# SyncE fetches the rows of six tiles one by one, with addresses from registers, and the histogram's overlay moves ten tiles down

### Which function is being tuned?

```python
h = jnp.maximum(_layernorm(x, axis=-1), 0.0)
# _L0_gnn_ref with row = src, col = dst
deg = jax.ops.segment_sum(ones, row, num_segments=n)
deg_inv = jnp.where(deg > 0, jax.lax.rsqrt(jnp.maximum(deg, 1.0)), 0.0)
norm = deg_inv[row] * deg_inv[col]
h_j = x[col]
c_e = comps[edge_type]
hj_b = c_e[:, :, None] * h_j[:, None, :]
msg = jnp.einsum('ebd,bdf->ef', hj_b, bases)
msg = msg * alpha[edge_type] * norm[:, None]
out = jax.ops.segment_sum(msg, row, num_segments=n)
# result
x + out
```

### What was edited?

Tiles 186 to 191 are no longer gathered by GpSimd. SyncE loads their `dst` as six rows of 128 numbers, reads four of these at a time into registers, and issues for each a DMA of one row of x (512 bytes): four rows behind each copy from copy 6 on, and the others when the copies are issued. GpSimd's gathers go by their number n among the 190 remaining tiles. ScalarE's statistics stop at group 46 until step 40, and all the groups left are due in that step. The histogram's overlay ends at tile 186 rather than 196, so the first gather that waits for the histogram is that of tile 105 and no longer of tile 115.

```diff
+    ROW_TILES = range(186, 192)
+    ROW_STEP = 40
+    ROW_LOAD = 4
+    POOL_TILES = [t for t in range(TILES) if t not in ROW_TILES]
     def gathers_until(t):
-        return min(TILES, FIRST_GATHERS + t // 2)
+        return min(len(POOL_TILES), FIRST_GATHERS + t // 2)
...
     def stats_until(step):
-        return min(STATS_BEFORE + 2 * (step + 1), gathers_until(sums_until(step - 1)) // GROUP)
+        if step >= ROW_STEP:
+            return GROUPS
+        return min(STATS_BEFORE + 2 * (step + 1), gathers_until(sums_until(step - 1)) // GROUP, ROW_TILES[0] // GROUP)
...
-        EARLY_TILE = TILES - -(-early // D)
+        EARLY_TILE = ROW_TILES[0] - -(-early // D)
...
+        row_idx = sb("row_idx", [len(ROW_TILES), P], I32)
...
+            sp.dma_start(row_idx[:], dst[ROW_TILES[0] * P:(ROW_TILES[-1] + 1) * P].rearrange("(t p) -> t p", p=P)) \
+                .then_inc(row_idx_loaded, 16)
+            def fetch_rows(a, b):
+                for r in range(a, b, ROW_LOAD):
+                    q, p = divmod(r, P)
+                    t = ROW_TILES[q]
+                    _, nodes = nc.values_load_multi_w_load_instructions(
+                        row_idx[q:q + 1, p:p + ROW_LOAD], engines=[mybir.EngineType.SP], min_val=0, max_val=N - 1,
+                        skip_runtime_bounds_check_because="an edge's end is a node, and the DMA checks its address")
+                    for i, node in enumerate(nodes):
+                        sp.dma_start(row(t)[p + i:p + i + 1, :], x[bass.ds(node, 1), :]) \
+                            .then_inc(row_fetched[t // GROUP - ROW_TILES[0] // GROUP], 16)
+            fetched = 0
             for i in range(FIRST_COPIES, COPIES):
                 copy(sp, i)
+                if i == FIRST_COPIES + COPY_RING:
+                    sp.wait_ge(row_idx_loaded, 16)
+                if i >= FIRST_COPIES + COPY_RING:
+                    fetch_rows(fetched, fetched + ROW_LOAD)
+                    fetched += ROW_LOAD
+            fetch_rows(fetched, len(ROW_TILES) * P)
...
-            def pace(t):
+            def pace(n):
...
-            def gather(t):
+            def gather(n):
+                t = POOL_TILES[n]
                 g = t // GROUP
-                pace(t)
+                pace(n)
...
             def row_sums(g):
-                act.wait_ge(row_gathered[g], 16 * GROUP)
+                fetched = sum(t in ROW_TILES for t in range(g * GROUP, (g + 1) * GROUP))
+                if fetched < GROUP:
+                    act.wait_ge(row_gathered[g], 16 * (GROUP - fetched))
+                if fetched > 0:
+                    act.wait_ge(row_fetched[g - ROW_TILES[0] // GROUP], 16 * P * fetched)
```

More of the change, by code:

```diff
@@ L82, in build @@
     HIST_GATHERS, FIRST_GATHERS = 56, 120
+    ROW_TILES = range(186, 192)
+    ROW_STEP = 40
+    ROW_LOAD = 4
+    POOL_TILES = [t for t in range(TILES) if t not in ROW_TILES]
+    assert ROW_TILES[-1] < E // P
     def gathers_until(t):
-        return min(TILES, FIRST_GATHERS + t // 2)
+        return min(len(POOL_TILES), FIRST_GATHERS + t // 2)
     def sums_until(step):
@@ L146, in build @@
         type_hot = part(TW, BF16).rearrange("p (b e) -> p b e", b=2)
-        assert at[0] <= TILES * D
+        assert at[0] <= ROW_TILES[0] * D
         def row(t):
@@ L228, in build @@
         beat_ended = sem("beat_ended")
+        row_idx_loaded = sem("row_idx_loaded")
+        row_fetched = [sem(f"row_fetched{g}") for g in sorted({t // GROUP for t in ROW_TILES})]
         type_row_loaded = [sem(f"type_row_loaded{b}") for b in range(TYPE_RING)]
@@ L350, in _ @@
             beats = [0]
-            def pace(t):
-                if 0 < t < HIST_GATHERS:
-                    pool.wait_ge(hot_used, t * TILES // HIST_GATHERS)
-                elif HIST_GATHERS <= t < FIRST_GATHERS:
+            def pace(n):
+                if 0 < n < HIST_GATHERS:
+                    pool.wait_ge(hot_used, n * TILES // HIST_GATHERS)
+                elif HIST_GATHERS <= n < FIRST_GATHERS:
                     for _ in range(2):
@@ L372, in _ @@
             pool.wait_ge(idx_ready, 1)
-            for t in range(FIRST_GATHERS):
-                gather(t)
+            for n in range(FIRST_GATHERS):
+                gather(n)
             gathered = FIRST_GATHERS
```

### Where does the old version spend its time?

The page is one execution under the profiler, slowest core; times in us unless marked ns, Lnnn a source line. Parts: engine busy times, 40 slices in busy tenths (PEclk is TensorE's granted clock), DMA queues, the critical chain, the costliest instruction groups (busy, mean ns, idle before and its releaser), DMA issues.

```text
span 721.2 us, 13608 instructions
## 1 busy us (share of the span) xinstructions
PE 562.8 (78%) x3922; PEld 399.7 (55%) x3922; DVE 593.3 (82%) x2624; ACT 364.7 (51%) x1494; POOL 562.7 (78%) x532
## 2 busy tenths in 40 slices
PE   4999996666667888567799879977888888889940
PEld 3766665444455665345566656655666566655620
DVE  7999999468768798656999999989999989997820
ACT  0345354545444888335556545664555565546620
POOL 3888888777778878878788878877888878776885
PEclk9999999789897999877999999999999999999975
DMA  8899999989984546344544554454545545444332
GB/s 278 274 344 322 348 324 325 344 294 315 312 297 68 97 85 121 52 77 65 110 69 88 91 107 84 86 96 91 85 96 96 99 80 98 80 60 85 33 34 25
DMA packets 56573, 108.88 MB, mean 151 GB/s; under 512 B 9339, under 2 KB 48264, under 8 KB 55684
## 3 DMA queue, kind: packets, MB, share of 16 engines
q0 software_dynamic: 34496, 25.72, 26.9%
q1 hardware_dynamic: 4688, 50.95, 19.1%
q10 hardware_dynamic: 17316, 31.36, 14.2%
HBM read 94.89 MB, written 64.61 MB: 221 GB/s over the span
## 4 chain that ended last, share of the span: by engine, by line
DVE 45%; PE 21%; issue 10%; DMA 9%; ACT 7%; POOL 7%; ACTq 1%; SPq 0%; POOLq 0%; DVEq 0%
DVE masked L477 9%; PE pst L737 8%; DVE part_sum L514 8%; PE pst L756 8%; DVE turned_hot L471 6%; DVE rows L454 6%; POOL out_dram L389 6%; DVE same L533 4%; DVE rows L455 4%; DVE rows L514 4%; DMA out_dram<-rows,scatter_idx 3%; DMA edge_row<-edge_rows 2%; ACT part_sum L646 2%; PE pst L764 2%; PE pst L766 2%
## 5 line engine op out<-in xcount | busy, mean ns | idle before, releaser
L389 POOL DMA_INDIRECT out_dram<-rows,scatter_idx x196 | 313.2, 1598 | 78.3 <-issue 46.4
L368 POOL DMA_INDIRECT rows<-in_x_dram,dst_i x196 | 226.4, 1155 | 68.9 <-issue 27.7
L737 PE MATMUL pst<-table_bits,turned_hot 128*128 128x198 f16 x1568 | 176.1, 260 | 72.1 <-DVE masked L477 53.5
L756 PE MATMUL pst<-bases_sb,h_turned 128*128 128x512 f32 x392 | 212.8, 626 | 0.0
L737 PEld LDWEIGHTS pst<-table_bits,turned_hot 128*128 128x128 f16 x1568 | 141.9, 102 | 100.1 <-issue 50.2
L514 DVE SCALAR_TENSOR_TENSOR part_sum<-pst,coef,part_sum 128x128 f32<-128x128 f32 x392 | 115.6, 344 | 77.3 <-ACT part_sum L646 65.3
L646 ACT ACTIVATE part_sum<-pst,coef 128x128 f32<-128x128 f32 x196 | 71.1, 363 | 167.1 <-PE pst L756 129.1
L764 PEld LDWEIGHTS pst<-rows,same 128*128 128x128 f32 x392 | 72.3, 196 | 149.0 <-issue 121.6
L477 DVE SCALAR_TENSOR_TENSOR masked<-iota_h,lo,pst 128x198 f32<-128x198 f16 x392 | 141.8, 416 | 10.9 <-PE pst L737 7.9
L764 PE MATMUL pst<-rows,same 128*128 128x128 f32 x392 | 81.0, 289 | 43.1 <-ACT rows L653 38.3
L591 ACT ACTIVATE scratch<-rows 128x128 f32<-128x128 f32 x196 | 57.9, 299 | 73.1 <-DMA rows<-in_x_dram,dst_i 72.7
(11 more groups left out here) (72 smaller groups left out, 438.5 us busy)
## 6 DMA issues: line engine op xcount, KB each, us to landing
out_dram<-in_x_dram SPq DMA_DIRECT2D x46, 1000.0 KB
src_row<-src_rows ACTq DMA_DIRECT2D x25, 512.0 KB
edge_row<-edge_rows ACTq DMA_DIRECT2D x44, 256.0 KB
out_dram<-in_x_dram ACTq DMA_DIRECT2D x4, 1000.0 KB
rows<-in_x_dram,dst_i POOLq DMA_INDIRECT x196
out_dram<-rows,scatter_idx POOLq DMA_INDIRECT x196
rows<-edge_rows ACTq DMA_DIRECT2D x10, 175.0 KB
edge_row<-edge_rows SPq DMA_DIRECT2D x5, 256.0 KB
```

The source lines that it names most:

```text
L368: pool.indirect_dma_start(row(t), None, x, bass.IndirectOffsetOnAxis(ap=dst_i[:, t:t + 1], axis=0)) \
L389: pool.indirect_dma_start(out, bass.IndirectOffsetOnAxis(ap=scatter_idx[:, t:t + 1], axis=0), row(t), None, compute_op=ALU.add) \
L737: last = pe.matmul(pst[:, LOOK + t % 2, k * LO:(k + 1) * LO], turned_hot[:, g % 2, c, k * W + j * P:k * W + (j + 1) * P], table[:, c * LO: ...
L756: pe.matmul(pst[:, PRODUCT + t % 4, :], h_turned[:, g % 2, j, :], bases_sb[:].rearrange("d b f -> d (b f)"), start=True, stop=True).then_i ...
```

### How long did it take before?

| | |
|---|---|
| time, median of 3 runs | 722.61 us (721.76 to 723.48) |
| profiled execution: its own time / its span | 723.03 us / 721.2 us |
| busy PE / DVE / ACT / POOL | 562.8 / 593.3 / 364.7 / 562.7 us |
| mean granted TensorE clock | 0.93 |
| indirect gathers, POOL L368 | 196, 226.4 us busy |
| indirect scatters, POOL L389 | 196, 313.2 us busy |
| share of the chain that ended last: DVE / PE / issue / DMA / ACT / POOL | 45 / 21 / 10 / 9 / 7 / 7 % |

### What did the forecast say?

The VectorE chain (masked, part_sum), which no gather carries, was taken to set GpSimd's waits, with plain scatters from about 676 us on. 722.6 - 1 (gain) + 3 (burst) = about 724.5 us, range 716 to 738.

### Faster or slower?

New time over old: 1.0072, so slower.

The changed kernel took 728.32 us (median of 7; 724.85 to 732.97) beside 722.65 us (720.76 to 724.30): a ratio of 1.0072, 95% interval 1.0038 to 1.0105, so 5.2 us slower by the ratio and 5.7 us by the medians.

What follows compares the result with a forecast made beforehand.

Steps and rivals of the forecast that it cites:

- Six gathers less bring nothing: GpSimd's last gathers, 591 to 623 us: 7.9 us saved, mostly waited again for ScalarE's rows; gain 0 to 2 us.
- The burst costs 2 to 3 us: ScalarE's 41st step, about 636 us: 24 sums and squares, 8.3 us, fall together; 2 to 3 us on the path.
- SyncE is just in time: SyncE's row issues between and behind copies: 0.5 to 0.7 us a row estimated, against 0.86 and 0.72 us available.
- The row fetches cost others nothing: SyncE's row DMAs: the forecast sum has no term for slowing other engines' transfers and leaves the copies' end unmoved.
- The sum: Whole kernel: 722.6 - 1 + 3 = about 724.5 us, with the copies' end where it was.
- the forecast's gain of 1 us: The sum's -1; the gain was put at 0 to 2 us, from two groups' statistics no longer waiting for a gather.

### Why was the prediction right in its direction and, for the first measurement, short in its size?

The main cause: the change makes ScalarE do the sums and squares (the statistics) of three groups of tiles, 24 instructions and 8.3 us, in one of the 49 steps, and this burst holds back the products and sums that ScalarE has to write in the same step. Put into the kernel before, with nothing else of the change, that alone took 725.7 us instead of 722.6 (ratio 1.0041, 1.0018 to 1.0064). With the statistics spread as before and all else of the change kept, the kernel took 723.5 us (1.0004, 0.9975 to 1.0032). With five groups in that step instead of three it took 731.2 us instead of 725.5 (1.0102, 1.0063 to 1.0142).

These medians lie close together for their intervals. The traces tell more, by the time from the scatter of tile 144 to that of tile 160, which encloses the burst:

| kernel | tiles 144 to 160 |
|---|---|
| before the change | 39.0 us |
| changed, statistics spread | 38.7 us |
| plain loads, statistics spread | 38.6 us |
| changed, first and second measurement | 41.5 and 41.5 us |
| plain loads, with the burst | 41.5 us |
| before the change, with the burst | 41.1 us |
| before the change, burst of five groups | 45.6 us |

The burst costs 2 to 3 us there with row fetches and without, with six gathers less and without.

- **Six gathers less bring nothing: right.** The prediction said that the 7.9 us which GpSimd saves lie in front of waits, and put the gain at 0 to 2 us. (It priced all six gathers as the shortest, 1.02 us; the last six took 1.02 to 1.20 us, 8.5 us with their gaps.) With six plain loads of other rows in the place of the gathers and the statistics spread, the kernel took 722.8 us, a ratio of 0.9999 (0.9977 to 1.0021), and from 600 us on GpSimd waited 11.7 us for ScalarE's rows instead of 6.2; in the changed kernel, which has the burst too, it waited 15.0 us. It had not been behind: before the change it already stopped for rows at 650 and 667 us. What a scatter waited for is a chain of VectorE, ScalarE and TensorE that holds no gather.
- **The burst costs 2 to 3 us: right, with some spread.** It measured 3.1 us in the kernel before, 1.6 us between two kernels with plain loads (by medians whose intervals overlap), and 2.1 to 2.9 us between tiles 144 and 160. The step took 13.4 us instead of 8.8. The path is this: ScalarE scales a tile's first product and writes a tile's sums in the same order of instructions as the statistics, so both come late; in the changed kernel's trace VectorE waited 0.62 and 1.93 us for the product, and GpSimd 3.1 and 2.0 us for the rows. About 60% of the burst's 8.3 us does not show in the time. ScalarE was busy only 6.4 us between 635 and 650 us before, and 14.1 us after, so its idle time took up most of the burst. With five groups little of that room was left: 5.5 us more work raised the loss from 0.41% to 1.02%, about 4.4 us. These two ratios come from different chips, and in the five-group trace the granted clock also fell, to 0.67 and 0.69 in two stretches of 5 us, so the 4.4 us are not shown to be ScalarE's alone.
- **SyncE is just in time: right, with more room than forecast.** A row took 0.61 us where 0.5 to 0.7 was estimated, and the last went out at 565.8 us, 68 us before the step that needs it; the copies' end did not move (first scatter at 218.1 us in both traces). The Trainium skill (Runtime: NRT & Kernel Launch, Instruction fetch mechanics) gives about 200 ns for a register in a TENSOR_LOAD. Here a load of four registers from SBUF took 559 ns in the median, 140 ns each, so for this source the measurement decides for less.
- **The row fetches cost others nothing: not contradicted, and not settled.** With the statistics spread, row fetches against plain loads are 723.5 against 722.8 us, and the intervals of the two ratios (0.9975 to 1.0032, 0.9977 to 1.0021) overlap almost wholly. They leave room for a cost of 2 to 3 us, and the row fetches by themselves were not timed. The traces with row fetches have their first scaled product at 135.2 to 144.0 us, those without at 131.6 to 134.5 us, one execution of each.
- **The sum: a third of the loss in the first measurement, above the loss in the second.** Forecast were 724.5 us, 1.9 us more than before; 728.3 was measured, 5.7 us more than 722.6. The burst makes 3.1 of the 5.7 us, against the 3 of the sum, and the forecast's gain of 1 us did not come. The last 2 to 3 us were not there when the same kernel was measured once more in a later set of runs (725.4 us beside 724.5, 1.0016, 0.9990 to 1.0042). In the first trace they are not in the burst's stretch either: it is 3.7 us late at the scatter of tile 144, ahead of the burst, where the second trace is 0.5 us late. Two sources are left for this rest. One is the scatter of executions and sets of runs: the kernel before alone has medians of 722.6, 724.5 and 725.5 us in three sets. The other is a delay by the row fetches in some executions. The first is the likelier, as a later set did not repeat the rest; neither is shown. What the runs hold is a loss of some 0.2 to 0.7%, and the burst's own 0.41% lies in its middle; the second measurement by itself does not tell a loss from none.

### What carries over to other kernels?

Before work is taken off an engine, look at what ends its waits just behind that work: an engine that stops for another one a few instructions later gives back nothing. When some work is put off "until its data is surely there", count how much then falls due together and in front of which instructions of its engine it stands, since engines with one order of instructions pass the delay to every consumer; here the last of the fetched rows had been issued 68 us and the last gather 38 us before that step, and with the statistics in their old steps the kernel took 723.5 us, no measurable loss. When medians lie within their scatter, look for a stretch of the trace that encloses the change and compare its length.

### What did the runs show that was not expected?

- A row fetch with its address in a register costs SyncE little: 225 ns for the DMA, 37 and 29 ns for the two register operations in front of it, and 559 ns for four loaded registers (all medians). That adds up to 0.43 us a row; at 0.61 us on average, a row took 0.18 us more than the medians say. GpSimd's indirect gather took 1.16 us for 128 rows.
- The copies left room for this. They went out every 3.94 us before. With four rows between two of them (1.5 to 2.0 us of issues, behind 0.9 us of register work), the last copy was issued at 204.9 us, against 206.2 before.
